# Fifteen-neighbour tile processed as the sixteenth of 26 tiles instead of the twenty-third, in a four-layer sparse graph network kernel

## The chip, the cores and the metric

The kernel runs on one core of a Trainium2 chip. The metric is the time on the device of one execution in microseconds (us), as the median of several. In the profile PE is TensorE's matmul, PEld its weight load, DVE VectorE, ACT ScalarE, POOL GpSimd and SP SyncE.

## The reference

A graph of 3327 nodes with 512 features each passes four layers. Every layer normalises the rows, applies relu, mixes each node with its neighbours, and adds the result to `x`.

```python
h = relu(layernorm(x)); x = x + L0(h, adj)   # mean of the neighbours, three weight matrices, relu
h = relu(layernorm(x)); x = x + L1(h, adj)   # graph attention, 8 heads
h = relu(layernorm(x)); x = x + L2(h, adj)   # graph attention, 4 heads, Hamilton product weights, elu
h = relu(layernorm(x)); x = x + L3(h, adj)   # graph attention, 1 head
# an attention layer, for each head:
Wh = h @ W
e = leaky_relu(f_src(Wh)[:, None] + f_dst(Wh)[None, :], 0.2)
out = softmax(where(adj > 0, e, NEG_INF), axis=-1) @ Wh
```

`adj` is drawn with probability 0.0012, so a node has about four neighbours.

## The kernel before

**Lists and tiles.** A first stage (to about 250 us) reads `adj`, makes a list of up to 16 neighbours for each node, and ranks the nodes by the number of neighbours. It cuts the ranked nodes into 26 tiles of 128. `SLOTS[t]` is the largest number of neighbours in tile `t`: 15 in tile 0, then 8, 7, 7 (tiles 1 to 3), 6, 6, 6 (4 to 6), 5 four times (7 to 10), 4 five times (11 to 15), 3 five times (16 to 20), 2 four times (21 to 24) and 1 in tile 25. Their sum is 119. For each tile and slot POOL issues one indirect DMA (L1148) that fetches for 128 nodes one row of the table `T` of the layer, some 2 KB for each partition. This text calls it a gather; a tile with n slots needs n gathers.

**Order.** `ORDER` lists the tiles in the order in which every layer takes them. The place in it is the step `s`, counted from 0. All loops of all engines run over the steps, and each engine executes its instructions in program order.

**The ring.** Gathers land in a ring `GB` of `NS = 32` places. `places()` gives the tiles of all layers consecutive places, and starts again at 0 where a tile would not fit. Before a gather POOL waits until the row that held its place has been used (`wait_used`): by the adds of VectorE in layer 0, by TensorE's sum (L771) in layers 1 and 2, by VectorE's multiply-add (L1605) in layer 3. It also waits until step `s - 8` is used up.

**Layer 0.** In round `r` VectorE first finishes some earlier steps (L1423, L1426, and the chain of small instructions of the norm), then waits for the gathers of step `r` (L1443), and adds its rows (L1455). The finish of a step needs a further indirect DMA of POOL, `XV` (L1169), of twice a gather's size, into one of five buffers; `XV_AFTER[s]` is the step after whose gathers it is issued, worked out from the running number of slots. For `s >= 5` it waits until step `s - 5` is finished.

**Layers 1 and 2.** In round `r` VectorE finishes step `r - 3`, weighs the rows of step `r - 1` (`weigh`, L1527; in layer 1 it also adds rows in pairs, L1539), and between them goes through the norm of step `r - 3` (its first instruction there is L1196) and through `shifted` of step `r` (L1485 to L1494), the first part of the softmax, whose first instruction waits for the step's gathers. `shifted` is entered after the second weighed row. ScalarE takes the exponentials, and `normalized` (L1504 to L1510) follows in round `r + 1`. TensorE adds the weighed rows in PSUM (L771), and in layer 1 multiplies by the next weights (L747).

**Layer 3.** Round `r` has `shifted` of step `r` first, then `normalized` and the multiply-adds of step `r - 1` (L1607, L1605), then TensorE transposes (L670) and multiplies (L822), VectorE adds (L1614) and POOL scatters the tile to `out` (L1185), the scatter of step `s - 8` behind the gathers of step `s`.

**Sets.** Two adjacent steps share one `shifted` and one `normalized` if their tiles are consecutive with equal slots and lie in consecutive places of the ring:

```python
c = 2 if ORDER[s + 1:s + 2] == [t + 1] and SLOTS[t + 1] == n and BASE[l, s + 1] == BASE[l, s] + n else 1
...
            for q in range(c):
                wait_gather(e, l, s + q)
```

A layer's gathers begin only when all rows of the layer before are stored in `T`.

Of the kernel before, what the change touches and what calls it, by code (L numbers as in the profile page):

```python
# [32 lines left out]
TILES_WITH = [26, 25, 21, 16, 11, 7, 4, 2, 1, 1, 1, 1, 1, 1, 1]  # L33
SLOTS = [sum(t < n for n in TILES_WITH) for t in range(NT)]
TOTAL = sum(SLOTS)
ORDER = [23, 24, 21, 22, 19, 20, 17, 18, 16, 25, 14, 15, 12, 13, 11, 9, 10, 7, 8, 5, 6, 4, 0, 1, 2, 3]
FIRST = [sum(SLOTS[t] for t in ORDER[:s]) for s in range(NT + 1)]
NS = 32
FIRST_XV = 14
# [5 lines left out]
def units(l, t):  # L45

    pairs = PAIRS[SLOTS[t]] if l == 1 else 0
    return [(2 * k, 2) for k in range(pairs)] + [(k, 1) for k in range(2 * pairs, SLOTS[t])]


def units_ahead(l, s):

    return sum(len(units(i, t)) for i in range(1, l + 1) for t in (ORDER if i < l else ORDER[:s]))

# [46 lines left out]
def places():  # L101

    base, before, held, at = {}, {}, [None] * NS, 0
    for l in range(4):
        for s, t in enumerate(ORDER):
            if at + SLOTS[t] > NS:
# [243 lines left out]
def edges(nc, ctx, g, dr):  # L350
# [99 lines left out]
    for l in (1, 2, 3):  # L450
        s = 0
        while s < NT:
            t, n = ORDER[s], SLOTS[ORDER[s]]
            c = 2 if ORDER[s + 1:s + 2] == [t + 1] and SLOTS[t + 1] == n and BASE[l, s + 1] == BASE[l, s] + n else 1
            for i in range(c):
# [4 lines left out]
                     or NT * (FIRST[r + 1] - FIRST[FIRST_XV]) >= (s - 2) * (TOTAL - FIRST[FIRST_XV])) for s in range(NT)]  # L460
    STEP_OF_LAST = ORDER.index(NT - 1)
    SETUP = dict(ident=2, xpad=3, mark=9, eight=10, start=11, id=13, upper=15, mrow=20, ones=21, we=22, ones16=23, classes=24, line=25,
# [1236 lines left out]
```

How the kernel before makes its waits and increments, by code:

```python
    def wait(self):  # L87
        if self.n:
            self.e.wait_ge(self.sem, self.n)
# [47 lines left out]
    def got(e, name):  # L137
        e.wait_ge(S[name], 1)
        e.sem_clear(S[name])
# [1 line left out]
    def step(e, name, instruction):  # L142
        instruction.then_inc(S[name], 1)
        e.wait_ge(S[name], 1)
        e.sem_clear(S[name])
# [5 lines left out]
        def move(dst, src, **how):  # L152
            e.dma_start(dst, src, **how).then_inc(S["moved"], 16)
            e.wait_ge(S["moved"], 16)
            e.sem_clear(S["moved"])
# [314 lines left out]
    def wait_pieces(e, name, t, n):  # L470
        e.wait_ge(S[name + "_0"], 16 * n)
        if t == NT - 1:
            e.wait_ge(S[name + "_1"], 16)
# [5 lines left out]
    def wait_gather(e, l, s):  # L480
        e.wait_ge(S[f"gather{s % 8}"], 16 * (l * sum(SLOTS[t] for t in ORDER[s % 8::8]) + sum(SLOTS[t] for t in ORDER[s % 8:s + 1:8])))
# [1 line left out]
    def wait_used(e, l, s, k):  # L484
        n = FIRST[s] + k + 1
        if l == 0:
            e.wait_ge(S["added"], adds_ahead(s + 1))
        elif l < 3:
            e.wait_ge(S["summed"], units_ahead(l, s) + max(i for i, (first, _) in enumerate(units(l, ORDER[s])) if first <= k) + 1)
        else:
            e.wait_ge(S["blended"], n)
# [5 lines left out]
    def wait_num_read(e, l, s):  # L498
        if l < 3:
            e.wait_ge(S["x_new"], l * NT + s + 1)
        else:
            e.wait_ge(S["y"], s + 1)
# [5 lines left out]
    def wait_out(e, name, t):  # L509
        n, last = (4, NT - 1) if name == "tout" else (2, STEP_OF_LAST)
        e.wait_ge(S[f"{name}{t % n}_0"], 16 * (t // n + 1))
        if t == last:
```

## Time and profile before

| | us |
|---|---|
| median of 3 runs (lowest to highest) | 1111.23 (1106.15 to 1111.57) |
| the profiled execution | 1109.11 |
| its span, first to last instruction | 1106.9 |
| first gathers of layers 0, 1, 2, 3 start at | 250.35, 486.4, 695.1, 894.7 |
| last gathers of layers 0, 1, 2, 3 start at | 455.81, 647.65, 859.33, 1074.28 |

The last two lines are read off POOL's timeline (L1148). They cut the kernel into a first stage, four stretches in which POOL gathers, and behind each a stretch of 30 to 48 us in which the last tiles are worked off.

### The profile page before, as it was taken

To read this page: it belongs to the slowest core of one execution; us is meant where nothing else is said; L and a number is where in the kernel's file an instruction comes from. 1 tells how busy PE (TensorE), PEld (TensorE's weight loads), DVE (VectorE), ACT (ScalarE), POOL (GpSimd) and SP (SyncE) were. 2 spreads that over 40 slices of the span, in tenths; PEclk is the share of its full clock that TensorE was granted. 3 is DMA by queue.
4 is the path that set the end of the run, shared out by engine and by line. 5 is a ranking of instruction groups with operands and counts; after the bars stand their busy time and mean duration, and the time that the engine had idled before them with its cause. 6 is when DMAs were issued, how large, how long until landed. Compare 5 with 4: busy or idle time off the path is not lost. (4 is left out here: it accounts for less than half of the span.)

```text
span 1106.9 us, 11271 instructions
## 1 busy us (share of the span) xinstructions
PE 844.4 (76%) x2786; PEld 471.1 (43%) x2786; DVE 774.2 (70%) x2327; ACT 430.3 (39%) x1277; POOL 634.1 (57%) x636
## 2 busy tenths in 40 slices
PE   0889869999928745959999989467799928876354
PEld 0344434433317534835666646244444523332121
DVE  3899986943349839938689995477899825646374
ACT  3677868111115423624554334355663511110000
POOL 5003401667767777437776730677777057777772
PEclk9999989999959986988999999898999959997767
DMA  9998998938878898647887841678778267776761
GB/s 358 413 395 336 386 393 251 324 104 267 267 248 285 284 233 284 202 153 214 246 245 209 227 128 47 177 232 239 222 211 229 72 155 205 203 206 196 199 189 73
DMA packets 87599, 257.49 MB, mean 233 GB/s; under 512 B 18694, under 2 KB 22182, under 8 KB 83433
## 3 DMA queue, kind: packets, MB, share of 16 engines
q0 software_dynamic: 46896, 157.18, 49.3%
q1 hardware_dynamic: 33116, 85.89, 21.1%
q10 hardware_dynamic: 7516, 13.63, 3.5%
q8 instruction: 25, 0.41, 0.1%
q14 instruction: 46, 0.38, 0.1%
HBM read 209.81 MB, written 53.66 MB: 238 GB/s over the span
## 5 line engine op out<-in xcount | busy, mean ns | idle before, releaser
L1148 POOL DMA_INDIRECT arena<-T,arena x476 | 497.7, 1046 | 266.5 <-issue 202.8
L771 PE MATMUL psum<-arena,misc 128*128 128x512 f32 x408 | 207.3, 630 | 32.9 <-DVE arena L1527 25.4
L747 PE MATMUL psum<-arena 128*128 128x264 f32 (+1 forms) x832 | 207.8, 394 | 0.9 <-ACT arena L869 0.9
L670 PE MATMUL psum<-misc,arena 128*128 128x128 f32 (+1 forms) x520 | 87.3, 294 | 153.6 <-ACT arena L853 93.0
L747 PEld LDWEIGHTS psum<-arena 128*128 128x128 f32 (+1 forms) x832 | 159.5, 195 | 59.3 <-issue 25.6
L1527 DVE TENSOR_TENSOR arena<-arena 128x512 f32<-128x512 f32 x238 | 157.4, 689 | 1.2
L670 PEld LDWEIGHTS psum<-misc,arena 128*128 128x128 f32 (+1 forms) x520 | 65.2, 150 | 198.3 <-ACT arena L853 109.5
L853 ACT ACTIVATE arena<-arena 128x512 f32<-128x512 f32 x104 | 85.0, 818 | 114.8 <-DVE arena L1405 70.0
L822 PE MATMUL psum<-arena 128*128 128x512 f32 (+1 forms) x208 | 110.3, 679 | 19.2 <-ACT arena L866 19.2
L771 PEld LDWEIGHTS psum<-arena,misc 128*128 128x128 f32 x408 | 75.4, 200 | 103.5 <-issue 66.8
L869 ACT ACTIVATE arena<-psum 128x128 f32<-128x128 f32 (+1 forms) x312 | 82.3, 283 | 88.8 <-PE psum L670 88.7
L1314 DVE FIND_INDEX8 arena<-arena 128x8 uint32<-128x674 f16 x130 | 108.9, 855 | 0.0
L689 PE MATMUL psum<-arena 128*128 128x512 f32 (+1 forms) x208 | 95.7, 600 | 1.3 <-ACT arena L888 1.2
L709 PE MATMUL psum<-arena 128*128 128x512 f32 (+1 forms) x208 | 96.1, 605 | 0.5 <-ACT arena L900 0.5
L866 ACT ACTIVATE arena<-psum 128x512 f32<-128x512 f32 (+1 forms) x52 | 30.9, 595 | 136.4 <-PE psum L670 92.2
L910 ACT ACTIVATE arena<-arena 128x3330 f16<-128x3330 int32 x26 | 77.3, 2974 | 10.6 <-DMA arena<-in_adj 7.2
L1485 DVE TENSOR_TENSOR arena<-arena 128x32 f32<-128x32 f32 (+20 forms) x51 | 9.6, 188 | 91.4 <-DMA arena<-T,arena 74.8
L822 PEld LDWEIGHTS psum<-arena 128*128 128x128 f32 (+1 forms) x208 | 42.7, 216 | 72.1 <-issue 45.7
L1605 DVE SCALAR_TENSOR_TENSOR arena<-arena 128x512 f32<-128x512 f32 x93 | 70.0, 753 | 2.3
L869 ACT ACTIVATION_READ_ACCUMULATOR arena<-psum 128x1 f32 x312 | 66.0, 211 | 0.0
L1455 DVE TENSOR_TENSOR arena<-arena 128x512 f32<-128x512 f32 (+1 forms) x65 | 59.5, 916 | 0.5
L709 PEld LDWEIGHTS psum<-arena 128*128 128x128 f32 (+1 forms) x208 | 37.4, 189 | 44.0 <-issue 43.2
(143 smaller groups left out, 972.5 us busy)
## 6 DMA issues: line engine op xcount, KB each, us to landing
arena<-in_adj SPq DMA_DIRECT2D x25, 1663.5 KB, 12.4
T<-arena SPq DMA_DIRECT2D x75, 260.0 KB, 3.8
arena<-T,arena POOLq DMA_INDIRECT x476, 4.2
T<-arena ACTq DMA_DIRECT2D x25, 256.0 KB, 9.4
XV<-in_x SPq DMA_DIRECT2D x1, 6400.0 KB, 29.8
XV<-arena ACTq DMA_DIRECT2D x25, 256.0 KB, 3.8
PW<-arena POOLq DMA_DIRECT2D x5, 1024.0 KB, 27.0
arena<-in_x SPq DMA_DIRECT2D x1, 3072.0 KB, 18.7
```

What stands on the lines that cost most here:

```text
L670: last = e.transpose(to[:, k * P:k * P + n], src[0:n, k * P:(k + 1) * P], ident[0:n, 0:n])
L689: last = e.matmul(p_own[t % 2][0:n, :], ht_of(t, t)[:, k, 0:n], W0[0][:, k, :], start=k == 0, stop=k == 3)
L709: e.matmul(p_own[s % 2][0:n, :], ht_of(t, t)[:, k, 0:n], W0[1][:, k, :], start=k == 0, stop=False)
L747: last = e.matmul(p_wh[m % 2][0:n, a, :], ht[:, k, 0:n], WL[l][:, k, a, :], start=k == 0, stop=k == 3)
L771: e.matmul(p_num[s % 3].rearrange("p (a o) -> p a o", a=2), ident, halves(GB[:, BASE[l, s] + of[n][0], :])[:, :, 0:HALF], start=n == 0, st ...
L822: last = e.matmul(p_num[s % 3][0:n, :], HT[m % 2][:, k, 0:n], W0[0][:, k, :], start=k == 0, stop=k == 3)
L853: e.activation(to[0:n, 0:D], X[0:n, t, :], ACT.Relu, bias=shift[0:n, :], scale=scale[0:n, :]).then_inc(S["h"], 1)
L869: e.activation(ht[:, k, 0:n], p_t[:, k * P:k * P + n], ACT.Copy, accum_out=HS[:, k, t:t + 1]).then_inc(S["ht"], 1)
L910: e.activation(MARK[t % 3].rearrange("p (s n) -> p s n", s=NSEG)[:, :, 0:SEG], ADJ[t % 3].bitcast(I32).rearrange("p (s n) -> p s n", s=NSE ...
L1148: e.indirect_dma_start(GB[:, BASE[l, s] + k, 0:ROW], None, dr["T"][l], bass.IndirectOffsetOnAxis(ap=(IDP if l else IDX)[:, t, k:k + 1], ax ...
L1314: picked = e.max_index(PICK[:, s * 8:s * 8 + 8], EIGHT, MARK[t % 3][:, s * PART:(s + 1) * PART])
L1527: return e.tensor_tensor(both, both, p, ALU.mult)
```

## The change

Tile 0 moves from step 22 to step 15. Steps 15 to 21 of before become steps 16 to 22; steps 0 to 14 and 23 to 25 keep their tiles.

```diff
-ORDER = [23, 24, 21, 22, 19, 20, 17, 18, 16, 25, 14, 15, 12, 13, 11, 9, 10, 7, 8, 5, 6, 4, 0, 1, 2, 3]
+ORDER = [23, 24, 21, 22, 19, 20, 17, 18, 16, 25, 14, 15, 12, 13, 11, 0, 9, 10, 7, 8, 5, 6, 4, 1, 2, 3]
```

All that is worked out from `ORDER` moves with it: `FIRST`, the places in the ring, the sets, `XV_AFTER`, and the number of each step's semaphores.

## Rows read from the trace of the kernel before

**Rows 1.** The page: busy time (share of the span) xinstructions of the engines.

```profile
PE 844.4 (76%) x2786; PEld 471.1 (43%) x2786; DVE 774.2 (70%) x2327; ACT 430.3 (39%) x1277; POOL 634.1 (57%) x636
```

**Rows 2.** Line L1148, all 476 gathers: time from issue to landing.

```profile
DMA to landing us min/median/max: 3.3/4.2/9.1
```

**Rows 3.** Windows of L1148: stretch, its length, POOL busy (gathers), then PE clock, DMA share, GB/s.

```profile
599.00:648.60 49.60, 38.60 (x37) 1.00 0.79 222
809.70:860.30 50.60, 39.61 (x37) 0.97 0.81 219
1028.90:1040.20 11.30, 8.59 (x9) 0.82 0.68 183
```

**Rows 4.** DVE timeline, layer 0: start, duration, line, operation, [idle before <-releaser].

```profile
330.38 0.20 DVE L1443 CAST arena<-arena 128x5 uint32<-128x5 f32 x1 [3.12 <-DMA arena<-T,arena]
...
378.25 0.17 DVE L1443 CAST arena<-arena 128x6 uint32<-128x6 f32 x1 [2.74 <-DMA arena<-T,arena]
...
389.58 0.17 DVE L1443 CAST arena<-arena 128x6 uint32<-128x6 f32 x1 [1.29 <-DMA arena<-T,arena]
...
415.73 0.17 DVE L1443 CAST arena<-arena 128x15 uint32<-128x15 f32 x1 [16.12 <-DMA arena<-T,arena]
...
427.59 0.75 DVE L1423 SCALAR_TENSOR_TENSOR arena<-arena 128x512 f32<-128x512 f32 x1
...
466.80 0.15 DVE L1443 CAST arena<-arena 128x7 uint32<-128x7 f32 x1
...
475.88 0.16 DVE L1405 SCALAR_TENSOR_TENSOR arena<-arena 128x1 f32<-128x1 f32 x1
```

**Rows 5.** POOL timeline, layer 0: steps 15 and 22 gather, step 21's XV.

```profile
320.54 0.97 POOL L1148 DMA_INDIRECT arena<-T,arena  x1 [0.30 <-issue]
...
408.22 0.95 POOL L1148 DMA_INDIRECT arena<-T,arena  x1 [0.30 <-issue]
...
429.84 1.01 POOL L1169 DMA_INDIRECT arena<-XV,arena  x1 [1.34 <-DVE arena L1426]
```

**Rows 6.** DVE timeline, layer 1, rounds 16, 18, 22 and 24.

```profile
581.66 0.14 DVE L1196 TENSOR_SCALAR arena<-arena 128x1 f32<-128x1 f32 x1
...
595.44 0.15 DVE L1196 TENSOR_SCALAR arena<-arena 128x1 f32<-128x1 f32 x1
...
625.69 0.29 DVE L1485 TENSOR_TENSOR arena<-arena 128x120 f32<-128x120 f32 x1 [1.37 <-DMA arena<-T,arena]
...
650.50 0.21 DVE L1485 TENSOR_TENSOR arena<-arena 128x56 f32<-128x56 f32 x1
```

**Rows 7.** DVE timeline, layer 2, rounds 16, 18, 23 and 24.

```profile
794.56 0.15 DVE L1196 TENSOR_SCALAR arena<-arena 128x1 f32<-128x1 f32 x1
...
808.10 0.15 DVE L1196 TENSOR_SCALAR arena<-arena 128x1 f32<-128x1 f32 x1
...
844.38 0.19 DVE L1485 TENSOR_TENSOR arena<-arena 128x32 f32<-128x32 f32 x1 [1.00 <-DMA arena<-T,arena]
...
857.11 0.18 DVE L1485 TENSOR_TENSOR arena<-arena 128x28 f32<-128x28 f32 x1
```

**Rows 8.** POOL timeline: first gather of step 22 in layers 1 and 2.

```profile
598.98 0.95 POOL L1148 DMA_INDIRECT arena<-T,arena  x1 [3.23 <-PE psum L771]
...
809.69 1.10 POOL L1148 DMA_INDIRECT arena<-T,arena  x1 [2.61 <-PE psum L771]
```

**Rows 9.** DVE timeline, layer 3: round 25's wait, step 25's rows, last add.

```profile
1078.84 0.17 DVE L1485 TENSOR_TENSOR arena<-arena 128x7 f32<-128x7 f32 x1 [3.45 <-DMA arena<-T,arena]
...
1086.48 4.70 DVE L1605 SCALAR_TENSOR_TENSOR arena<-arena 128x512 f32<-128x512 f32 x6
...
1097.37 0.69 DVE L1614 TENSOR_TENSOR arena<-arena,psum 128x512 f32<-128x512 f32 x1 [4.19 <-PE psum L822]
```

**Rows 10.** PE timeline, layer 3: the products of steps 24 and 25.

```profile
1086.76 5.69 PE L822 MATMUL psum<-arena 128*128 128x512 f32 x8 [0.74 <-ACT arena L866]
...
1093.63 3.70 PE L822 MATMUL psum<-arena 128*128 128x512 f32 x8 [0.74 <-ACT arena L866]
```

## The prediction, made before the changed kernel ran

> **What bounds the kernel now.** I read the page first. No engine is busy throughout: PE 76%, DVE 70%, POOL 57% [rows 1]. So the bound changes by stage, and I went on to POOL's timeline of gathers, then to DVE's timeline at the instructions that wait for them (L1443 in layer 0, L1485 behind it), and to the chain of waits for the tail. Four things are to be seen.
>
> POOL issues gathers one behind the other in every layer. Its pace is 49.6 / 37 = 1.34 us a gather at the end of layer 1 and 50.6 / 37 = 1.37 us at the end of layer 2, where DVE weighs rows at the same time, but 11.3 / 9 = 1.26 us in a stretch of layer 3 where DVE waits [rows 3]. A gather lands 4.2 us after its issue at the median [rows 2].
>
> In layer 0 DVE waits 16.1 us for the fifteen gathers of step 22, and before that 2.7 and 1.3 us; from 415.7 to 476.0 us it is then never short of work [rows 4]. The next layer's first gather starts 10.4 us after that end. So layer 0 ends by DVE, and DVE's waits count.
>
> In layers 1 and 2 DVE runs behind the gathers. The fifteen-row step costs it only 1.4 us of waiting in layer 1, and the step behind it 1.0 us in layer 2 [rows 6, 7]. POOL is held by the ring instead: 3.2 and 2.6 us before step 22 [rows 8].
>
> Layer 3 ends by POOL. DVE has nothing to do for 3.5 us before the last seven gathers land; behind them come two tiles of rows on DVE, two products on PE, and the last add at 1097.4 [rows 9, 10].
>
> **The change part by part.** No instruction of the gathers, sums or products is added or removed: 119 gathers a layer before and after. The change moves work and regroups it.
>
> *Layer 0, waits moved.* The fifteen gathers now start where step 15 starts, at 320.5 [rows 5]. Fourteen intervals at 1.34 are 18.8 us. From the last issue at 408.2 to DVE's release at 415.7 it took 7.5 us before [rows 4, 5]. DVE is then released at 320.5 + 18.8 + 7.5 = 346.8, where before it went on at 330.4. From there its work is what it was: 476.0 - 330.4 = 145.6 us less the waits 2.7 + 1.3 + 16.1, so 125.5. If it finds no other wait it ends at 472.3, 3.7 us sooner. It should find none. With five finishes queued at round 16 DVE is late, so POOL, not DVE, waits next. POOL waits of this kind exist before (1.3 us at step 21's XV [rows 5]). The first now is the XV of step 9: fifteen gathers, five XVs and step 16's gathers from 320.5 bring POOL to it at about 354, and it needs step 4 finished. DVE comes to its finishes 427.6 - 415.7 = 11.9 us after its release [rows 4], here some 3 us later, as four norms are pending instead of two (an estimate), so at about 362. Behind that XV in POOL's queue stand 55 gathers and 15 XVs; at 1.34 and 1.3 us they bring the last gather to about 456, where it was, and its landing to 460. DVE comes to round 25 at 472.3 less 9.2 (476.0 - 466.8 [rows 4]), at 463. That is in time, by less than a slow landing. Bounds: with 4.2 us instead of 7.5 behind the fifteen gathers the gain is 7.0; if two such XV waits are paid in full at the end, it is 0. I take **-3.0**.
>
> A rule that bears on the 7.5: the Trainium skill, DMA: Bandwidth & Descriptors, section Issuing engines are not separate DMA queues, says that all issues interleave on the same 16 DMA engines, whoever starts them. By it the fifteen gathers and the double-sized XVs around them queue up, and the median landing would be too low here, as the row of step 22 shows; by the median the sum would be 3.3 us lower.
>
> *Sets.* Before there are 17 in a layer, after 18. Tiles 12 and 13 fall apart, since the ring now wraps between them; 9 and 10 do too; the pairs 7-8 and 5-6 stay; and tiles 2 and 3 (steps 24 and 25) become a pair, at places 14 to 27. A set costs DVE seven small instructions of some 0.18 us (the row at 857.1 [rows 7]), 1.2 us where DVE is the bound. Up to round 24 there is one more set there, and after it one fewer. The one of tile 13 lies in rounds where DVE waits for ScalarE anyway; I count 0.2 for it.
>
> *The new wait.* `shifted` of a set waits for both tiles' gathers. In round 24 it now waits for the gathers of step 25, the last of the layer, with six of step 23's eight rows and all of steps 24 and 25 behind it in DVE's order. Before, it waited in that round for step 24 alone.
>
> When do they land? In layers 1 and 2 the ring decides. The fourth gather of step 18 needs the place of tile 0's first row, which is weighed in round 16. Round 16's norm stands at 581.7 in layer 1 and 794.6 in layer 2 [rows 6, 7]. From such a norm to POOL's release it took 598.98 - 595.44 = 3.5 and 809.69 - 808.10 = 1.6 us in round 18 [rows 6 to 8]. So that gather is issued at 585.4 and 796.4 (with the 0.2). Behind it are 46 gathers: 1 + 5 + 6 + 6 + 6 + 8 + 7 + 7. At 1.34 and 1.37 us that is 61.6 and 63.0 us, and the last is issued at 647.0 and 859.4, landed at 651.2 and 863.6. Later places come free in time, since from round 17 on DVE frees 5 rows in 6 to 7 us, about POOL's own pace, and starts 11 gathers ahead.
>
> Layer 1: `shifted` of round 24 stood at 650.5 [rows 6]; now at 651.2, less 1.2 for the set saved behind it: **-0.5**. The 1.4 us of waiting at step 22 are in this, they turn into waiting here. Bounds: never a wait, -1.4 + 0.2 = -1.2; a landing of 7.5, +2.8.
>
> Layer 2: it stood at 857.1 [rows 7]; now at 863.6, less 1.2: **+5.3**. Bounds: at 1.26 a gather they land at 796.4 + 58.0 + 4.2 = 858.6, +0.3; with a landing of 7.5, +8.6. I take the pace of rows 3 in this same stretch, since DVE weighs rows through all of it. PE's sums, which end this layer together with DVE, catch up during the wait and don't add to it.
>
> On the pace the Trainium skill speaks: GPSIMD Engine Reference, section Specifications, says that GpSimd's SBUF interfaces are shared with VectorE, with contention for VectorE instructions in a two-port mode or with two SBUF inputs. L1527 has two, and the trace agrees, 1.37 against 1.26. By that rule the slower pace holds while DVE weighs; without it the sum would be 5 us lower.
>
> *Layer 3.* POOL never waits for the ring (tile 0's places were used by steps 5 to 10, long blended; its own rows are freed faster than POOL comes round), so the last gather lands where it did, and DVE goes on at 1078.8. But `shifted` stands first in the round, so now step 23's eight rows lie behind the wait too. A row costs 4.70 / 6 = 0.78 us [rows 9], eight 6.3, less the 0.6 of a `normalized` saved. On PE the three products follow one another: step 23's starts cold at the 5.7 us of the row at 1086.8, the others take 3.7 [rows 10], and only the last is exposed, as before. DVE's last row ends at 1091.2 + 5.7 = 1096.9; PE then frees at about 1098, and transposes, copies and multiplies to 1103.1, where the last add stood at 1097.4: **+5.7**. Bounds: +4 (DVE idle before the last landing lets POOL go at 1.26 for some 15 gathers), +8 (the last product at 5.7 instead of 3.7). DVE's 16 us of waiting for the fifteen rows in layer 3 lies earlier and is worth nothing, as POOL sets the end.
>
> **Sum.** -3.0 - 0.5 + 5.3 + 5.7 = +7.5. The profiled execution took 1109.1 us, so 1116.6; the median of the three runs is 2.1 higher, so 1118.7, of which I drop 0.7 because DVE's idle stretches let POOL go at the faster pace for a few gathers in each layer: **1118.0** as a median. What a measurement can tell here is about 0.5%, 5.6 us.
>
> **The rivals.**
> A. *The last gathers come in time in layer 2* (POOL at 1.26 a gather, or places freed sooner). For it: 11 gathers' lead; against it: the measured pace. Then -3.0 - 1.0 + 0.3 + 5.7 = +2.0: 1113. Chance 0.22.
> B. *Layer 0 gives nothing back*, since POOL's queue, held at the XV of step 9, makes the last gathers late, and landings are slow in layers 1 and 2. Then 0 + 2 + 6.5 + 5.7 = +14: 1125. Chance 0.12.
> C. *Faster: layer 0's wait is removed, not moved.* If the fifteen rows were in when DVE comes to step 15, all 20.1 us would be gained, and the sum is 7.5 + 3.0 - 20.1 = -9.6: 1101.6. It decides at a landing by about 336; the five gathers of before ended at 330.4, ten more cost 13 us at POOL's pace. Chance 0.08.
> D. *The change does nothing that counts*: waits move, DVE's slack at each layer's end absorbs the pair. Against it: 3.5 us of DVE idle before the last landing in layer 3 leave no slack there. 1111. Chance 0.08.
>
> The forecast has 0.50. Of it about a fifth, and A, D lie within 0.5%: same 0.37. Faster is C and a little of D: 0.08. Slower is the rest: 0.55. The range reaches from A with a good layer 0 and D (1109.5) to B (1125); it leaves out C and the ends of the others. Within the forecast alone the bounds of the terms give 1114 to 1123.
>
> **What would show it.** In layer 0: L1443 with the 128x15 form waits about 15 us at about 347, no other long wait behind it, DVE's last norm near 472. In layers 1 to 3: one L1485 of the double form (128x112, 128x56, 128x14) in round 24; in layer 2 with about 6 us of waiting for DMA before it, in layer 1 with 1, in layer 3 some 19 us, followed by 22 rows of L1605. Layer 0's gathers to layer 1's first should shrink by 3 us, layer 1's by 0.5, layer 2's grow by 5, layer 3's to the end by 6. Wrong I would be if POOL's last gather in layer 2 starts well before 50 us after step 22's ring wait (pace), or if POOL stalls in layer 0 move its last gather past 459.

## The result and the profile after

| | us |
|---|---|
| kernel before, median of 4 runs on the same chip | 1110.88 (1106.15 to 1111.57) |
| changed kernel, median of 4 runs | 1131.62 (1131.09 to 1132.44) |
| ratio, 95% interval | 1.0179 [1.0148, 1.0209] |

The change costs 20.7 us. The direction was forecast, the size was not: +7.5 was summed, and 1131.6 lies 6.6 us above the range. The same changed kernel, executed once more on another occasion, took 1126.73. Beside it the kernel before took 1113.31 in one execution and 1110.6 as the median of 17, so the loss there is 16 us, by a single execution of the changed kernel.

The quickest way to see where it lies is POOL's timeline of gathers (L1148): a layer is counted from its first gather to the first gather of the next, the last layer to the end of the span.

| layer | before, two profiles | changed, two profiles | difference of the first two | forecast |
|---|---|---|---|---|
| 0 | 236.0, 235.5 | 240.0, 236.0 | +4.0 | -3.0 |
| 1 | 208.7, 208.2 | 210.0, 209.9 | +1.3 | -0.5 |
| 2 | 199.7, 199.9 | 210.5, 208.9 | +10.8 | +5.3 |
| 3 | 212.2, 212.5 | 217.9, 218.4 | +5.7 | +5.7 |

With 0.6 us more before the first gather these make the 22.5 us between the two spans, 1106.9 and 1129.4. By the second profiles the four differences are +0.5, +1.7, +9.0 and +5.9. Layer 3 came as forecast; layer 2 did in neither pair, and of layer 0's +4.0 the second pair shows almost nothing.

The page's busy times of the changed kernel, beside [rows 1], show again how little such a line tells: DVE's and POOL's work is larger by 3 us, PE's by 9.

```profile
PE 853.2 (76%) x2786; PEld 476.3 (42%) x2786; DVE 776.8 (69%) x2348; ACT 430.3 (38%) x1280; POOL 637.3 (56%) x636
```

**Layer 0.** DVE's timeline of the changed kernel in its first profile, the waits for gathers (L1443) and the last instruction of the last norm (L1405), beside [rows 4]:

```profile
347.12 0.17 DVE L1443 CAST arena<-arena 128x15 uint32<-128x15 f32 x1 [19.30 <-DMA arena<-T,arena]
...
441.17 0.17 DVE L1443 CAST arena<-arena 128x8 uint32<-128x8 f32 x1 [2.65 <-DMA arena<-T,arena]
...
455.79 0.38 DVE L1443 CAST arena<-arena 128x7 uint32<-128x7 f32 x1 [1.63 <-DMA arena<-T,arena]
...
469.69 0.17 DVE L1443 CAST arena<-arena 128x7 uint32<-128x7 f32 x1 [2.88 <-DMA arena<-T,arena]
...
478.72 0.16 DVE L1405 SCALAR_TENSOR_TENSOR arena<-arena 128x1 f32<-128x1 f32 x1
```

DVE is released for the fifteen rows at 347.1, where 346.8 was worked out. But three waits of 2.65, 1.63 and 2.88 us stand behind it, where the forecast had none. POOL's timeline of the same kernel, beside [rows 5], says why: step 9's XV, the last gather behind it, and what lies between.

```profile
365.04 1.01 POOL L1169 DMA_INDIRECT arena<-XV,arena  x1 [10.04 <-DVE arena L1426]
366.36 1.00 POOL L1148 DMA_INDIRECT arena<-T,arena  x1 [0.30 <-issue]
...
464.30 1.02 POOL L1148 DMA_INDIRECT arena<-T,arena  x1 [0.30 <-issue]
```

POOL stands for 10.0 us at that XV, with 55 gathers and 15 further XVs up to the last of them behind it in its order. Its last gather starts at 464.3, and 456 was forecast.

**Layers 1 and 2.** DVE's timeline, `shifted` of round 24 in layer 1, the norm of round 16 and `shifted` of round 24 in layer 2, beside [rows 6, 7]:

```profile
657.06 0.28 DVE L1485 TENSOR_TENSOR arena<-arena 128x112 f32<-128x112 f32 x1 [2.69 <-DMA arena<-T,arena]
...
802.40 0.15 DVE L1196 TENSOR_SCALAR arena<-arena 128x1 f32<-128x1 f32 x1 [0.27 <-ACT arena L970]
...
872.79 0.22 DVE L1485 TENSOR_TENSOR arena<-arena 128x56 f32<-128x56 f32 x1 [7.79 <-DMA arena<-T,arena]
```

The doubled forms 128x112 and 128x56 are the new pair. POOL's timeline of layer 2 has the gathers whose landings it waits for: the first row is the first gather of step 17, the second the fourth of step 18, the third the layer's last.

```profile
791.77 1.27 POOL L1148 DMA_INDIRECT arena<-T,arena  x1 [4.92 <-PE psum L771]
...
803.50 0.95 POOL L1148 DMA_INDIRECT arena<-T,arena  x1 [0.56 <-PE psum L771]
...
868.39 0.95 POOL L1148 DMA_INDIRECT arena<-T,arena  x1 [0.30 <-issue]
```

From the second to the third it took 64.9 us for 46 gathers, 1.41 us each.

PE's timeline has step 23's last six sums behind the wait (two instructions each, so x12), and the windows (length, busy time of PE, PEld, DVE, ACT and POOL, PE clock, DMA share, GB/s) the clock there:

```profile
873.66 8.38 PE L771 MATMUL psum<-arena,misc 128*128 128x512 f32 x12 [7.42 <-DVE arena L1527]
```

```profile
873.00:880.00 7.00, 6.33 (x8) 2.68 (x9) 6.83 (x24) 1.29 (x3) 0.00 (x0) 0.53 0.00 0
880.00:890.00 10.00, 10.00 (x40) 5.49 (x38) 9.69 (x29) 5.11 (x18) 0.00 (x0) 1.00 0.07 28
```

PE had nothing to do for 7.4 us, and then worked at 0.53 of the full clock, which is almost wholly the lower of its two levels, 1.2 GHz, before it was granted 2.4 GHz.

**Layer 3.** DVE's timeline, `shifted` of round 24, the last six rows of each of the three tiles behind it (22 rows in all) and the last add, beside [rows 9]:

```profile
1096.61 0.17 DVE L1485 TENSOR_TENSOR arena<-arena 128x14 f32<-128x14 f32 x1 [15.75 <-issue]
...
1098.74 4.70 DVE L1605 SCALAR_TENSOR_TENSOR arena<-arena 128x512 f32<-128x512 f32 x6
...
1105.09 4.70 DVE L1605 SCALAR_TENSOR_TENSOR arena<-arena 128x512 f32<-128x512 f32 x6
...
1110.82 4.70 DVE L1605 SCALAR_TENSOR_TENSOR arena<-arena 128x512 f32<-128x512 f32 x6
...
1120.70 0.69 DVE L1614 TENSOR_TENSOR arena<-arena,psum 128x512 f32<-128x512 f32 x1 [4.00 <-PE psum L822]
```

Three groups of rows stand behind the wait instead of two. PE's products of the three tiles, beside [rows 10], are close to the forecast, the first at 5.2 us (5.7 forecast) and the last at 3.7:

```profile
1105.35 5.17 PE L822 MATMUL psum<-arena 128*128 128x512 f32 x8 [0.74 <-ACT arena L866]
1111.69 3.70 PE L822 MATMUL psum<-arena 128*128 128x512 f32 x8 [0.74 <-ACT arena L866]
1116.96 3.70 PE L822 MATMUL psum<-arena 128*128 128x512 f32 x8 [0.74 <-ACT arena L866]
```

### The profile page after: what moved, and what is told of

Its sections match the earlier page's. It is cut to its first block and busy times, and to the rows that moved or that the text cites. A ratio compares the mean times of both kernels' runs of the same rounds, so it can differ in the third digit from the quotient of the medians.

```text
span 1129.4 us, 11294 instructions
## 1 busy us (share of the span) xinstructions
PE 853.2 (76%) x2786; PEld 476.3 (42%) x2786; DVE 776.8 (69%) x2348; ACT 430.3 (38%) x1280; POOL 637.3 (56%) x636
## 3 DMA queue, kind: packets, MB, share of 16 engines
q1 hardware_dynamic: 33116, 85.89, 20.7%
## 5 line engine op out<-in xcount | busy, mean ns | idle before, releaser
L1148 POOL DMA_INDIRECT arena<-T,arena x476 | 498.5, 1047 | 272.9 <-issue 210.4
L747 PE MATMUL psum<-arena 128*128 128x264 f32 (+1 forms) x832 | 212.7, 401 | 0.9 <-ACT arena L869 0.9
L747 PEld LDWEIGHTS psum<-arena 128*128 128x128 f32 (+1 forms) x832 | 163.0, 199 | 60.9 <-issue 25.8
L709 PE MATMUL psum<-arena 128*128 128x512 f32 (+1 forms) x208 | 96.1, 605 | 0.6 <-ACT arena L900 0.6
L1485 DVE TENSOR_TENSOR arena<-arena 128x32 f32<-128x32 f32 (+22 forms) x54 | 10.1, 188 | 106.4 <-DMA arena<-T,arena 73.0
L822 PEld LDWEIGHTS psum<-arena 128*128 128x128 f32 (+1 forms) x208 | 43.7, 221 | 73.4 <-issue 46.9
L709 PEld LDWEIGHTS psum<-arena 128*128 128x128 f32 (+1 forms) x208 | 37.4, 189 | 44.2 <-issue 43.2
```

The lines of the kernel that those rows point to most:

```text
L709: e.matmul(p_own[s % 2][0:n, :], ht_of(t, t)[:, k, 0:n], W0[1][:, k, :], start=k == 0, stop=False)
L747: last = e.matmul(p_wh[m % 2][0:n, a, :], ht[:, k, 0:n], WL[l][:, k, a, :], start=k == 0, stop=k == 3)
L822: last = e.matmul(p_num[s % 3][0:n, :], HT[m % 2][:, k, 0:n], W0[0][:, k, :], start=k == 0, stop=k == 3)
L1148: e.indirect_dma_start(GB[:, BASE[l, s] + k, 0:ROW], None, dr["T"][l], bass.IndirectOffsetOnAxis(ap=(IDP if l else IDX)[:, t, k:k + 1], ax ...
```

## The experiments

The theory after the result: the new pair of tiles 2 and 3 costs most of the loss (layers 1 to 3), and the XV list that follows from the new order costs the rest (layer 0). The rivals: the place of the fifteen rows itself, or the set of tiles 12 and 13 that falls apart. Medians of all runs, the median of the kernel before that ran beside each, and the ratio of the two. The rows were taken in four sessions on different chips, so a difference between two rows is safest by their ratios:

| kernel | median | before beside it | ratio, 95% |
|---|---|---|---|
| no pair of tiles 2, 3 | 1113.27 | 1111.08 | 1.001 [0.9989, 1.0031] |
| before, with the wait alone | 1124.37 | 1111.08 | 1.0119 [1.0084, 1.0153] |
| old XV list | 1122.84 | 1111.08 | 1.0102 [1.007, 1.0133] |
| before, tiles 12, 13 apart | 1110.85 | 1111.08 | 0.9991 [0.9975, 1.0008] |
| no pair and old XV list | 1106.83 | 1110.6 | 0.9961 [0.9943, 0.9978] |
| PE kept at work | 1126.82 | 1110.6 | 1.0145 [1.0121, 1.0168] |
| wait behind step 23's rows | 1116.22 | 1109.23 | 1.0068 [1.0049, 1.0087] |
| step 9's XV one step later | 1126.4 | 1109.23 | 1.0154 [1.0137, 1.017] |
| wait behind step 23's rows, old XV list | 1109.5 | 1110.6 | 1.000 [0.9986, 1.0014] |

And the layers of each one's profile, counted as above:

| kernel | 0 | 1 | 2 | 3 |
|---|---|---|---|---|
| no pair | 233.3 | 207.9 | 202.1 | 214.4 |
| before, with the wait | 232.9 | 209.6 | 205.5 | 219.9 |
| old XV list | 231.4 | 210.2 | 208.0 | 219.0 |
| before, 12, 13 apart | 232.9 | 208.8 | 203.3 | 213.8 |
| no pair, old XV list | 228.7 | 208.3 | 203.0 | 212.2 |
| PE kept at work | 235.7 | 210.2 | 211.0 | 217.3 |
| wait behind the rows | 235.9 | 208.1 | 200.4 | 211.3 |
| XV one step later | 231.9 | 209.9 | 208.5 | 218.5 |
| wait behind, old XV list | 227.4 | 207.6 | 205.2 | 211.7 |

A layer of one profile is not as sure as a median: layer 0, with the same instructions in it, took 233.3 to 240.0 in the five profiles of the changed order that have its own XV list, and 232.9 to 236.0 in four of the old order. Differences of under some 3 us there are not read. Layer 2 varies too: in the two kernels with the wait behind the rows, which are the same in that layer, it took 200.4 and 205.2, of which 2.6 us are POOL's last 46 gathers (63.2 and 65.8 us). The profiled executions of the two kernels with the wait behind the rows, 1110.18 and 1104.87, were also their fastest, so their rows flatter them.

**No pair.** On the changed kernel, in `sets`:

```diff
-c = 2 if ORDER[s + 1:s + 2] == [t + 1] and SLOTS[t + 1] == n and BASE[l, s + 1] == BASE[l, s] + n else 1
+c = 2 if s != 24 and ORDER[s + 1:s + 2] == [t + 1] and SLOTS[t + 1] == n and BASE[l, s + 1] == BASE[l, s] + n else 1
```

> The changed kernel, with steps 24 and 25 kept as two sets. Theory (the pair's wait costs as read from the changed trace): no wait of 7.8 us before L1485 in round 24 of layer 2, and TensorE not left idle there. Layer 3 from its first gather to the end falls by 5.7 us, layer 2 from 210.5 by about 9, layer 1 from 210.0 by about 1.5; layer 0 stays at 240.0 between first gathers. Together some 16 us below the changed kernel, near 1115, still some 5 above the kernel before. Rival (the order itself makes the last gathers late, the pair only shows it): layer 2 falls by 3 us at most and layer 3 by less than 2, together under 6.

1113.27, so 13.5 to 18.4 us of the loss are gone, depending on which of the two times of the changed kernel one counts, and the kernel is level with before. In layer 2 `shifted` of round 24 now has no wait before it. DVE's timeline, step 23's `shifted`, then steps 24 and 25:

```profile
851.52 0.18 DVE L1485 TENSOR_TENSOR arena<-arena 128x32 f32<-128x32 f32 x1
858.71 0.18 DVE L1485 TENSOR_TENSOR arena<-arena 128x28 f32<-128x28 f32 x1
867.08 0.18 DVE L1485 TENSOR_TENSOR arena<-arena 128x28 f32<-128x28 f32 x1
```

Counted from its layer's start, 694.1, round 24 stands at 164.6 us, against 162.0 before (857.11 less 695.1) and 171.8 in the changed kernel (872.79 less 701.0). By these three profiles the pair costs 7.2 of those 9.8 us; the other 2.6 are less than layer 2 varies between profiles.

**The wait alone.** On the kernel before, `shifted` of round 24 waits for step 25's gathers too, and nothing else is changed:

```diff
-for q in range(c):
+for q in range(c + (s == 24)):
     wait_gather(e, l, s + q)
```

> The kernel before, with one wait added: in round 24 of layers 1 to 3 the first instruction of shifted waits for step 25's gathers too, with all else as before. Theory: this alone costs what the pair costs. Layer 3 +6 to +7 us (the eight rows of step 23 come behind the landing), layer 2 +6.4 for the later landing (863.5 against 857.1) and 1 to 2 more for TensorE restarting at its lower clock, layer 1 +1.5; together about +15, near 1126. Rival (the pair's wait is absorbed, what costs is the place of the fifteen-row tile): under +5 in all, layer 2 under +2.

+13.3 us, with the old order and the old sets. Its DVE timeline in layers 2 and 3 and its PE timeline in layer 2 show the same picture as the changed kernel's, somewhat smaller in layer 2:

```profile
863.33 0.19 DVE L1485 TENSOR_TENSOR arena<-arena 128x28 f32<-128x28 f32 x1 [6.88 <-DMA arena<-T,arena]
...
1084.02 0.17 DVE L1485 TENSOR_TENSOR arena<-arena 128x7 f32<-128x7 f32 x1 [9.65 <-issue]
```

```profile
864.18 6.83 PE L771 MATMUL psum<-arena,misc 128*128 128x512 f32 x12 [4.76 <-DVE arena L1527]
```

So the cost is the wait, not another property of the set. Layer 3 is 7.7 us longer than before, 2.0 more than in the changed kernel; its step 25 has `shifted` and `normalized` of its own here, which the pair saves, and that they make up the 2.0 isn't shown.

**The old XV list.** On the changed kernel, the list is written out as the kernel before had it. The computed one is 14 four times, then 15 five times, and from step 9 on 16, 17, 17, 18, 18, 19, 20, 20, 21, 21, 22, 22, 23, 23, 23, 24, 25.

```diff
+XV_AFTER = [14, 14, 14, 14, 15, 16, 16, 17, 17, 18, 19, 19, 20, 20, 21, 21, 22, 22, 22, 22, 22, 23, 23, 23, 24, 25]
```

> The changed kernel, with XV_AFTER held at the values of the kernel before, so that one XV instead of five follows step 15's gathers and five follow step 22's. Theory (POOL's queue, held some 10 us at step 9's XV behind the fifteen rows, costs layer 0 its gain): POOL issues step 17's gathers near 356 instead of 366.4, no hold over 3 us there, and the time between the first gathers of layers 0 and 1 falls from 240.0 to about 232 (DVE's work alone), 8 us below the changed kernel. Rival (the fifteen gathers early are slow in themselves, as DVE waits 19 us for them either way): it stays above 237.

1122.84, 3.9 to 8.8 us less than the changed kernel. POOL's longest stop for DVE in this part of layer 0 is now

```profile
414.88 1.00 POOL L1168 DMA_INDIRECT arena<-XV,arena  x1 [1.76 <-DVE arena L1425]
```

and DVE's last norm ends layer 0 at

```profile
471.99 0.16 DVE L1404 SCALAR_TENSOR_TENSOR arena<-arena 128x1 f32<-128x1 f32 x1
```

The forecast of 472.3 for that row was right here, 0.9 us early when counted from the layer's start. Two further kernels with this list, below, were 3.6 and 4.9 us early, so the agreement is in part chance. The list had not been touched in the diff; it moved since it is computed from the running number of slots.

**Tiles 12 and 13 apart.** On the kernel before:

```diff
-c = 2 if ORDER[s + 1:s + 2] == [t + 1] and ...
+c = 2 if s != 12 and ORDER[s + 1:s + 2] == [t + 1] and ...
```

> The kernel before, with steps 12 and 13 kept as two sets in layers 1 to 3. Theory as predicted: the extra set lies in rounds where DVE waits for ScalarE, 0.2 us a layer, no difference to be measured. Rival: it is a link of the chain of each round, and the rounds 12 to 14 of layer 2 lengthen by 2 us, as the changed trace seems to show (anchor of round 14 at 89.2 against 86.9 us into the layer); then +2 to +3 us in all.

1110.85 in ten runs, no difference; the interval reaches to +0.9 us. The seven more small instructions a layer are hidden, and this rival is out. Its profile has 203.3 us in layer 2 all the same, 3.5 more than before, and 232.9 in layer 0, which says how far single layers may be trusted.

**No pair and the old XV list.** Both edits on the changed kernel; the fifteen rows at step 15 and the sets of tiles 9 and 10 and of 12 and 13 apart are what is left of the change.

```diff
-c = 2 if ORDER[s + 1:s + 2] == [t + 1] and ...
+c = 2 if s != 24 and ORDER[s + 1:s + 2] == [t + 1] and ...
+XV_AFTER = [14, 14, 14, 14, 15, 16, 16, 17, 17, 18, 19, 19, 20, 20, 21, 21, 22, 22, 22, 22, 22, 23, 23, 23, 24, 25]
```

> The changed kernel with both repairs: steps 24 and 25 as two sets, and XV_AFTER at the values of the kernel before. Theory: the pair's waits (18 us) and the hold of POOL in layer 0 (9 us) are separate, so their repairs add up to 27 us below the changed kernel, near 1104 to 1106, some 5 below the kernel before; DVE's last norm of layer 0 stands near 472, layer 3 takes 212 to 214 us. Rival (the pair's repair had taken up the slack that the other one used): no better than 1111.

1106.83 in twelve runs (1101.35 to 1109.85), 3.8 us below before, with an interval that leaves 1 out. So the move of the fifteen rows by itself is worth something, in layer 0, where the three profiles with the old list have 227.4 to 231.4 us and the four of the old order 232.9 to 236.0. DVE's waits there show it: from step 15 on they are 17.0 and 1.6 us in this kernel, where they were 3.1, 2.7, 1.3 and 16.1. The fifteen rows' wait is as long as ever, but the ones beside it are nearly gone. In layer 2 its profile has 3 us more than before, which is no more than that layer varies. It is the version that beats both kernels, by less than the 0.5% that was named as the bound.

**The changed and the first kernel once more.** Neither has an edit; they give a second profile of each.

> The changed kernel once more, to see how far its stages vary from one profiled execution to the next. If the layers' lengths are properties of the kernel they come within 2 us of 240.0, 210.0, 210.5 and 217.9; if layer 0's 240.0 was partly chance, as the 233.3 of the kernel with two sets suggests, it comes out near 234.

> The kernel before once more, for the same purpose: its layers took 236.0, 208.7, 199.7 and 212.2 us; the runs of kernels whose layer 0 is the same instruction for instruction took 232.9 there, so 233 to 236 is expected, and 200 to 203 in layer 2.

1126.73 and 1113.31. The layers agree with the first profiles within 0.5 us for before. For the changed kernel layer 0 is 4.0 us shorter and layer 2 1.6. In it POOL is held at step 9's XV for the same 10.04 us, and layer 2's `shifted` waits 5.83 us instead of 7.79.

**PE kept at work.** On the changed kernel, twelve more products in layer 2 between the second and third sums of step 23, where PE was idle; nothing reads their result:

```diff
+if l == 2 and s == 23 and n == 2:
+    for _ in range(12):
+        e.matmul(psum[:, 7, :], ident, GB[:, BASE[l, s], 0:D], start=True, stop=True)
```

> The changed kernel with twelve extra matmuls of 128x512 on an unused bank of PSUM, placed in TensorE's order of layer 2 just where it waits for step 23's third weighed row; their result is not used. Theory (the pair's wait lets TensorE's clock fall, and the sums behind it restart at half the clock): step 23's twelve sums take 5.5 us instead of 8.4, and from L1485 in round 24 of layer 2 to the next layer's first gather it takes 37 us instead of 38.7; about 1.5 us less in all. Rival (the tail is DVE's alone): the sums go faster, the tail stays at 38.7.

The PE timeline shows the added products (24 instructions), then the twelve sum instructions behind the wait, and the window the clock there:

```profile
862.84 10.46 PE L766 MATMUL psum<-arena,misc 128*128 128x512 f32 x24
873.14 5.32 PE L774 MATMUL psum<-arena,misc 128*128 128x512 f32 x12
```

```profile
873.00:880.00 7.00, 7.00 (x26) 3.73 (x25) 6.86 (x21) 3.25 (x10) 0.00 (x0) 1.00 0.00 0
```

The sums take 5.32 us instead of 8.38, and from `shifted` of round 24 to the next layer it takes 37.2 us instead of 38.7, or 37.6 in the second profile of the changed kernel. Two more kernels with the pair's wait and no added products took 38.2 and 37.4 (the old XV list, and step 9's XV one step later). So keeping PE at work shortens that stretch by 0.2 to 1.5 us. The median, 1126.82, is that of the other execution of the changed kernel, 1126.73, and doesn't show it.

**The wait behind step 23's rows.** On the changed kernel, with the pair: in round 24 the instructions of `shifted` (`go(sh)`) no longer stand between step 23's rows but behind them, in layers 1 to 3.

```diff
-                        go(sh)
+                        if r != 24:
+                            go(sh)
```

(The same condition stands before the three other calls of it ahead of the rows; the loop behind the rows then runs it.)

> The changed kernel with the pair of steps 24 and 25 kept, but in round 24 of layers 1 to 3 shifted stands behind all rows of step 23 in VectorE's order instead of in front of (layer 3) or among them (layers 1, 2). Theory (the pair costs by what stands behind its wait, not by its wait): layer 3 falls from about 218 to 213, since step 23's eight rows now run while the last gathers are on their way; layer 2 from about 209.5 to 205, since six rows and their sums move ahead of the wait and TensorE idles less; layer 1 by 1 to 2; about 10 to 12 below the changed kernel. Rival (the last landing alone sets the end, whatever stands behind it): under 3 in all.

1116.22. DVE's timeline, `shifted` of round 24 in layers 2 and 3, and the last add:

```profile
863.26 0.22 DVE L1485 TENSOR_TENSOR arena<-arena 128x56 f32<-128x56 f32 x1 [2.62 <-DMA arena<-T,arena]
...
1081.72 0.18 DVE L1485 TENSOR_TENSOR arena<-arena 128x14 f32<-128x14 f32 x1 [9.20 <-issue]
...
1099.63 0.69 DVE L1618 TENSOR_TENSOR arena<-arena,psum 128x512 f32<-128x512 f32 x1 [4.09 <-PE psum L822]
```

The wait for the last gather is still there, 2.62 us, but step 23's rows are done when it begins. The kernel is 10.5 to 15.4 us faster than the changed one with the pair in place, and 3 slower than without it. So most of the pair's cost was not the wait but the ready work that stood behind it.

**Step 9's XV later.** On the changed kernel:

```diff
+XV_AFTER[9] = 17
```

> The changed kernel with one entry of XV_AFTER changed: step 9's XV behind step 17's gathers instead of step 16's. Theory (POOL is held because that one XV comes too early, not by the number of XVs): step 17's five gathers go out at about 354 instead of 366, the hold behind them is 3 to 4 us instead of 10, DVE finds step 23 to 25 landed (waits of 2.7, 1.6 and 2.9 us gone), and layer 0 falls by 4 to 6 us from the 235.7 to 240.0 seen. Rival (the hold only moves by one step): layer 0 stays above 235.

POOL's stop at that XV shrinks from 10.04 to 2.79 us,

```profile
365.06 1.01 POOL L1170 DMA_INDIRECT arena<-XV,arena  x1 [2.79 <-DVE arena L1427]
```

three smaller ones follow (1.26, 0.75 and 1.34 us), and DVE's waits in rounds 24 and 25 fall to 0.40 and 1.79. Layer 0 took 231.9 us in the profile. The median is 1126.4, only 0.3 below the changed kernel's second time, though the first stage was 3 us longer in the profile. So the one entry explains POOL's long stop, and the median doesn't settle how much of what the list costs is due to it.

**The wait behind the rows, with the old XV list.** The edits of two kernels above together, the pair kept:

```diff
-                        go(sh)
+                        if r != 24:
+                            go(sh)
+XV_AFTER = [14, 14, 14, 14, 15, 16, 16, 17, 17, 18, 19, 19, 20, 20, 21, 21, 22, 22, 22, 22, 22, 23, 23, 23, 24, 25]
```

> Both repairs in the other form: the pair of steps 24 and 25 kept with shifted behind step 23's rows in round 24, and XV_AFTER at the values of the kernel before. Theory: the effects add. Layer 0 at 229 to 232 us as in the two kernels with that list, layer 1 at 208, layer 2 at 200 to 202, layer 3 at 211 to 212; 1116.2 less 6 to 9, so 1107 to 1110 by the medians and some 3 below the kernel with two sets by the layers, so 1103 to 1107. Rival (the tail of layer 3 is bound by POOL's last gathers and nothing is left): equal to the kernel with two sets, 1106.8.

1109.5, level with before, and 2.7 above the version without the pair. The pair's saved set doesn't pay for its wait. The old list is worth 6.7 us here (1116.22 less 1109.5) and 6.4 without the pair (1113.27 less 1106.83); the one with the full pair had 3.9 to 8.8. Counted against the kernel before that ran beside each, the first two are 8.1 and 6.0, so the list costs 6 to 8 us, and the closeness of 6.7 and 6.4 is chance.

## Why the prediction was wrong

Of the 14.3 us by which the four layers missed the sum of +7.5 in the first two profiles, 7.0 lie in layer 0, 5.5 in layer 2, 1.8 in layer 1 and none in layer 3. In the second two 9.6 were missed: 3.5, 3.7, 2.2 and 0.2. So two terms failed, the gain of layer 0 and the size of what the pair costs in layer 2.

**Layer 0, -3.0: the step that failed is POOL's pace to the last gather.** Five profiles have this layer instruction for instruction. In us from the layer's first gather, beside the forecast:

| | forecast | changed | changed, second | no pair | PE kept at work | wait behind the rows |
|---|---|---|---|---|---|---|
| DVE released for the fifteen rows | 96.4 | 96.1 | 93.9 | 92.4 | 93.5 | 92.9 |
| POOL let go at step 9's XV | 111.7 | 114.0 | 111.8 | 110.3 | 111.4 | 110.8 |
| from there to the last gather | 94 | 99.3 | 99.4 | 97.8 | 99.4 | 100.2 |
| last gather | 205.7 | 213.3 | 211.3 | 208.1 | 210.8 | 211.1 |
| DVE's last norm | 222 | 227.7 | 225.5 | 222.8 | 225.2 | 225.4 |

The stop at step 9's XV was named, with POOL's arrival at 354 (355.0 measured) and its release. The step that failed is "at 1.34 and 1.3 us they bring the last gather to about 456, where it was", and with it "That is in time": the 55 gathers and 15 XVs took 99.3 us, 1.42 us each, and in all five profiles 4 to 6 us more than the 94. The pace had been taken from the end of layer 1. Layer 0's own stood in the trace of the kernel before: from step 15's first gather to the last one, 320.54 to 455.81, 95 gathers and XVs took 135.3 us, which is 1.42 each as well. In the first profile POOL was also let go 2.4 us late, and the last gather came at 464.3. DVE's own work behind its release was right (124.6 us, 125.5 forecast), but it waited 7.2 us for gathers and ended at 478.7.

That DVE's release agreed to 0.3 us in the first profile is luck: in the other four it came 2.5 to 4 us earlier. Step 15's gathers began 70.1 us into the layer there, as forecast (70.2), but at 67.7 to 68.8 in the others, and from the last of the fifteen to the release it took 6.1 to 6.9 us in the five, not 7.5.

The old list confirms the cause: the last gather came 203.4 us into the layer instead of 208.1 to 213.3, and the medians fell by 6 to 8 us. This is rival B's mechanism, which had been given 0.12. The margin of 3 us between gather and need was smaller than the error of the pace. B's price for it was 0, and the two pairs of profiles have +4.0 and +0.5. The 4.0 us between the changed kernel's two profiles lie in part before DVE's release for the fifteen rows (2.2 us) and in part behind it (1.8, of which 1.6 in the wait for the last gathers, 2.88 and 1.27); what makes the early gathers slower on one occasion stays open.

**Layer 1, -0.5: too low by 2.** The pair waited 2.69 us. POOL's release was right (98.9 us into the layer, 99.0 forecast); the last gather started at 161.6 (160.6 forecast), and DVE went on 4.4 later. Behind that the saved set brought 0.6 us, not 1.2. Removing the pair gives 207.9 us against 210.0.

**Layer 2, +5.3: right in mechanism, half the size.** Counted from the layer's start, in the first profile against the forecast: the release of the fourth gather of step 18 came 1.2 us later (102.5 against 101.3), 46 gathers at 1.41 instead of 1.37 took 1.9 us more, the landing 0.2, and the tail behind `shifted` was 2.3 us longer (38.7, where 37.6 less 1.2 for the saved set was forecast). These four make the 5.5 us between +5.3 and +10.8. In the second profile, against the same forecast, they are 1.9, 0.2, 0.7 and 1.2. Four profiles with the pair's wait in front of step 23's rows and no added products have 208.0 to 210.5 us, so +8.1 to +10.8. Only one part of the miss is in all four: the tail was 37.4 to 38.7 us, where 36.4 was forecast. So the 1.2 us of the saved set weren't seen; PE's slower sums, below, may have taken them up.

By the profiles of the changed kernel and of the one without the pair 7.2 us at `shifted` are the pair's. Whether the order by itself adds the other 2.6 isn't settled: in the version without the pair DVE waits there for ScalarE, and ScalarE for a reason that its row doesn't name. Timeline of ACT, then of DVE, in round 18:

```profile
816.05 0.81 ACT L853 ACTIVATE arena<-arena 128x512 f32<-128x512 f32 x1 [2.96 <-issue]
```

```profile
817.60 0.15 DVE L1196 TENSOR_SCALAR arena<-arena 128x1 f32<-128x1 f32 x1 [1.91 <-ACT arena L970]
```

In the changed kernel the same ACT row waits 2.09 us for the store of a tile's rows to the table. That these stores are late behind the denser gathers was only argued, and the profile of before with tiles 12 and 13 apart has a layer 2 as long (203.3) with the old order.

**PE "catch up during the wait and don't add".** Half wrong. The sums of step 23 hang on DVE's rows, which stood behind the wait, so PE ran idle for 7.42 us and came back at the lower clock: six sums in 8.38 us, in 5.32 when it was kept at work. The Trainium skill, TensorE: Matmul & The Clock Gate, section HAM oscillation — how this bites in real kernels, says that a wait for data between bursts lets the clock fall, so that the next burst starts at the lower rate; the trace agrees, with 0.53 granted behind the wait and 1.00 with PE kept at work. In three more profiles with that wait the six sums took 7.31, 7.92 and 7.05 us, after 5.5, 7.7 and 11.3 us without work. Of the 3.1 us at most 1.5 reached the layer's end.

**Layer 3, +5.7: right in mechanism, exact in part by luck.** It was 5.7 in the first pair of profiles and 5.9 in the second, by the terms given: three groups of rows behind the wait, the last product at 3.7 us. But the stretch behind the wait grew by 4.7 and by 6.4 us in the two pairs, and the end of that wait, counted from the layer's start, moved by +1.0 and -0.4; the forecast had +5.7 and 0. With the wait behind step 23's rows the layer took 211.3.

**Sets.** That tiles 12 and 13 fall apart was put at 0.2 us, and measured as nothing.

**The rivals.** A (last gathers in time) and D (nothing counts) are out, C (the wait of layer 0 vanishes) too: it stood at 19.30 us. B was nearest, at 1125, 1.7 below the second occasion and 6.6 below the first; its other condition, slow landings in layers 1 and 2, was not met (4.4 us where 4.2 was counted). What no case held is B together with layer 2 at or above the upper bound of +8.6: the bounds of that term varied pace and landing, but neither the release nor the tail.

**What stays open:** the 5 us between the two occasions of the changed kernel, where the profiles have layer 0 shorter by 4.0 and layer 2 by 1.6; the 2.6 us of layer 2 that the pair doesn't explain; and how much of the XV list's cost is the one stop at step 9's XV.

## What to carry to other kernels

Where an edit changes an order, list all that is computed from it first: here the two derived things, one merged set and one schedule of side transfers, made the whole loss, and the move without them gained 3.8 us. A wait costs what is ready and stands behind it on its engine, so a merge of two tiles belongs behind the work of the tile before; even there this one, at the end of a layer, cost 2.7 us more than no merge. Take a pace from the stage that it is used for: layer 0's own 1.42 us was in the trace when 1.34 was borrowed from layer 1. And where a forecast ends in "in time, by 3 us" after a chain of 70 issues, that margin is no result but an even chance.

## What the runs showed that was not expected

POOL's pace per gather was 1.41 us in layer 2 and 1.42 us per transfer in layer 0, where DVE works through rows, against 1.26 us where DVE waits [rows 3]. What slows it was not tested. And the time of layer 0, with the same instructions, varied between 233.3 and 240.0 us from profile to profile, more than most of the effects that were looked for.
